# Reordering the first and last microseconds of a four-layer graph network: dummies, values, one bias transfer, one normalisation and the last sixteen products

## The chip, the cores and the metric

The kernel runs on all 8 cores of one Trainium2 chip, four on each of its two dies. Each core computes one of the eight batch elements on its own; nothing is exchanged. A core has five instruction streams that run side by side and meet only through semaphores: TensorE (PE in the profile; PEld is its weight load), VectorE (DVE), ScalarE (ACT), GpSimd (POOL) and SyncE (SP), which here only issues DMAs. The time counted is the device time of the slowest core, in microseconds.

## The reference

Four graph layers follow one another, each on `h = relu(layernorm(x))` and each added back to `x` (1024 nodes, 128 features). For the change only the first and the last matter:

```python
# layer 0: four heads of 32, attention in 8 chunks of 128 neighbours
scores = jnp.einsum('bhnd,bhjcd->bhnjc', q, kc) / sqrt(Dh)
scores = jnp.where(mask == 0, -10.0, jnp.clip(scores, -10.0, 10.0))
ctx = jnp.einsum('bhnjc,bhjcd->bhnd', softmax(scores), vc)      # v = x @ Wv.T + bv
out = layernorm(ctx @ Wo.T + bo + x) * gamma + beta
# layer 3: eight heads of 16
e = leaky_relu(e_src[..., :, None] + e_dst[..., None, :]) + softplus(beta) * log(adj + eps)
attn = softmax(where(adj > 0, e, -inf))
h = jnp.einsum('bhij,bhjf->bhif', attn, x_proj)
return x + h @ W_out.T
```

Layer 1 is a one-head layer of the kind of layer 3, layer 2 a four-head attention of the usual kind.

## The kernel before

**Head.** SP loads `x`, the four matrices of layer 0 (`wT`), then the eight chunks of the transposed adjacency (`edge`, 512 KB each, L315), then the other weights. ACT issues the load of `rows` (640 KB: the bias and scale rows, each copied to all 128 partitions, L993) as soon as `x` is there. While DVE and POOL compute the layer norm, PE has no work and multiplies the identity by itself 14 times (`keep_clock`, L449), so that its clock is not at the lower level when work comes. Then `first_projections` runs: it transposes `h` by halves (L443), computes keys and queries for both halves (L499), and last the values of all nodes (`project_values(0)`, L465). PE takes instructions in the order written, so the first scores (L531) stand behind the values.

Scores of layer 0 go by chunk: four products of 32 rows each (L531), then the mask added by products of `maskB` with the identity (L539), then ACT's exponential (L847), DVE's clip (L1141), and PE's sums and weighted values (L555). DVE's order at the start is: queries of half 0 (L1077), mask of chunk 0 (L1069), queries of half 1, values plus bias (L1063, which needs `rows`), masks of chunks 1 and 2, clip, mask of chunk 3, clip. POOL meanwhile applies the relu to `hn` (L366) and adds two bias rows (L368 and L369, both need `rows`).

**Tail.** Layer 3 has 8 heads in two groups `g` of four, and 8 chunks of neighbours `c`: 16 steps `n = 8 g + c`. In each step four tiles of 128x1024 weights are made, one for each head `k` of the group: `k` = 3 (and 2 in four of the steps) by ACT and then POOL (L429), the others by DVE in one instruction each (L1382). Two tables, `VECTOR_ORDER` and `POOL_ORDER`, say in which order. For the last two steps, 14 and 15, DVE takes head 0 of both, head 1 of both, head 2 of both; POOL makes head 3.

PE multiplies each tile by the values of its head. Head `k` writes PSUM partitions 32k to 32k+31, so it uses 32 of the array's 128 columns, and the four heads of a step stand next to each other in the program:

```python
for i in range(NH):            # two halves of 512 nodes, L764
    for h in range(4):
        last = mm(sums3[32 * h:32 * h + 32, i * HALF:(i + 1) * HALF], v3[:, c, 4 * g + h, :],
                  tile3(n, h)[:, i * HALF:(i + 1) * HALF], ...)
```

Before step 13 PE transposes the finished sums of the first group (L438). Between head 1 and head 2 of the last two steps DVE divides these by their row sums (`normalise(0, None)`, L1363 and L1365, with a wait of DVE for its own result behind each). When step 15 is done by halves, ACT copies the sums (L986), PE transposes (L443), DVE normalises group 1 (L1363, L1365), PE transposes again, ACT copies (L990), PE applies `W_out` (L465), DVE adds `x` (L1396) and SP stores.

## Time and profile before

| | |
|---|---|
| median of 3 runs (lowest, highest) | 303.5 us (303.24, 303.63) |
| the profiled execution | 303.49 us |
| its span on the slowest core (5) | 301.7 us |
| spans of the eight cores | 299.6 to 301.7 us |
| busy: PE, DVE, ACT, POOL | 85%, 80%, 68%, 52% |
| share of the chain that ended last: PE, DVE, ACT | 51%, 10%, 3% |

The span runs from a core's first instruction to its last; the device time lies 1.8 us above it. A busy share is the time in which an engine had something in work, averaged over very different stages; it does not say which engine a given stage waits for. That is read from the timeline of a stage, from what ended an engine's idle time there, and from the chain of work that ended last. PE's end times are modelled, so its rows are best read by their starts.

### The profile page before, as it was taken

How to read it: one execution, taken by the hardware profiler on the slowest of the kernel's cores; microseconds unless marked ns; L12 is line 12 of the kernel's file. 1: busy time of each engine (PE TensorE's matmuls, PEld its weight loads, DVE VectorE, ACT ScalarE, POOL GpSimd, SP SyncE). 2: the span in 40 equal slices, each digit the busy share in tenths (PEclk: the TensorE clock that was granted, in tenths of full speed). 3: DMA queues.
4: the chain of work that ended last, by engine and by line, in shares of the span. 5: the costliest groups of instructions: out<-in, count | busy, mean ns of one | idle time of the engine just before them, and what ended most of it. 6: DMA issues, size and time to landing. Idle time of an engine off the chain costs nothing.

```text
span 301.7 us, 5206 instructions; the slowest of 8 cores (299.6 to 301.7 us)
## 1 busy us (share of the span) xinstructions
PE 257.9 (85%) x2021; PEld 140.5 (47%) x2021; DVE 242.1 (80%) x431; ACT 204.1 (68%) x280; POOL 156.7 (52%) x96
## 2 busy tenths in 40 slices
PE   4979788999954859889799999999998499598885
PEld 4632121232222559847477777777765122122224
DVE  4487999889968388785899888888575999999953
ACT  1356767778676898155488787888413899879921
POOL 7462275947442500149999990000030379977950
PEclk9999999999999579999799999999999959777999
DMA  6995000000000010002430000000000000000001
GB/s 151 263 343 194 0 2 1 0 2 0 3 0 1 24 45 2 0 2 78 155 115 3 2 2 0 2 2 0 4 1 0 1 2 0 0 2 0 0 2 70
DMA packets 3912, 11.15 MB, mean 37 GB/s; under 512 B 688, under 2 KB 944, under 8 KB 3888
## 3 DMA queue, kind: packets, MB, share of 16 engines
q1 hardware_dynamic: 3600, 10.16, 10.7%
q10 hardware_dynamic: 288, 0.66, 0.9%
q8 instruction: 16, 0.26, 0.3%
q14 instruction: 8, 0.07, 0.1%
HBM read 10.29 MB, written 0.52 MB: 36 GB/s over the span
## 4 chain that ended last, share of the span: by engine, by line
PE 51%; DVE 10%; ACT 3%; issue 2%; POOL 0%; DVEq 0%; ACTq 0%; POOLq 0%
PE psum L443 11%; PE acc L766 8%; PE psum L628 7%; PE acc L648 6%; DVE ring L1382 3%; PE psum L616 3%; PE psum L459 3%; PE acc L616 2%; PE acc L759 2%; DVE tiles L1382 1%; PE psum L465 1%; PE psum L673 1%; PE psum L488 1%; PE psum L489 1%; PE psum L720 1%
## 5 line engine op out<-in xcount | busy, mean ns | idle before, releaser
L429 POOL TENSOR_TENSOR tiles<-tiles,edge 128x1024 f32<-128x1024 f32 x20 | 46.9, 2380 | 20.0 <-ACT tiles L971 20.0
L847 ACT ACTIVATE ring<-psum 128x1024 f32<-128x1024 f32 x32 | 31.2, 1023 | 18.0 <-PE psum L539 18.0
L345 POOL TENSOR_SCALAR rstd<-mv 128x4 f32<-128x4 f32 x10 | 2.5, 245 | 76.8 <-DVE mv L1040 76.8
L1280 DVE CUSTOM_DVE_ANT_0 ring<-psum,maskB 128x1024 f32<-128x1024 f32 x32 | 38.8, 1215 | 0.2 <-PE psum L628 0.2
L913 ACT ACTIVATE ring<-ring,small 128x1024 f32<-128x1024 f32 x32 | 36.7, 1146 | 2.9 <-DVE small L1280 2.9
L766 PE MATMUL acc<-tiles,v 128*32 128x512 f32 x128 | 34.0, 678 | 1.2 <-POOL tiles L429 1.2
L443 PE MATMUL psum<-ident,ring 128*128 128x128 f32 x256 | 33.9, 276 | 0.0
L395 POOL TENSOR_TENSOR xs<-xs,tC 128x512 f32<-128x512 f32 x13 | 20.1, 1548 | 26.2 <-DVE tC L1151 26.2
L443 PEld LDWEIGHTS psum<-ident,ring 128*128 128x128 f32 x256 | 29.9, 142 | 5.6 <-issue 1.5
L408 POOL TENSOR_SCALAR maskB<-v 128x1024 bf16<-128x1024 int32 x8 | 29.0, 3634 | 3.3 <-issue 1.3
L1382 DVE SCALAR_TENSOR_TENSOR ring<-psum,vn,edge 128x1024 f32<-128x1024 f32 x24 | 29.1, 1277 | 1.4 <-issue 0.7
L766 PE MATMUL acc<-ring,v 128*32 128x512 f32 x96 | 27.0, 725 | 1.1 <-DVE hT L1382 1.1
L1141 DVE TENSOR_SCALAR ring<-ring 128x1024 f32<-128x1024 f32 x26 | 23.1, 898 | 4.8 <-ACT ring L847 4.5
L628 PE MATMUL psum<-stacks 128*128 128x512 f32 x64 | 23.9, 460 | 1.9 <-DVE small L1280 1.0
L971 ACT ACTIVATE tiles<-tiles,vn 128x1024 f32<-128x1024 f32 x20 | 23.0, 1152 | 0.7
L555 PE MATMUL acc<-ring,ones 128*32 128x512 f32 x128 | 17.0, 605 | 6.9 <-DVE ring L1141 3.6
L648 PE MATMUL acc<-pair,vn 128*32 128x128 f32 x128 | 19.6, 278 | 0.2 <-ACT hT L921 0.2
L531 PE MATMUL psum<-kq 32*128 32x512 f32 x128 | 18.2, 639 | 0.8 <-ACT ring L847 0.8
L970 ACT ACTIVATE tiles<-pair,vn 128x1024 f32<-128x1024 f32 x16 | 18.2, 1139 | 0.0
L555 PE MATMUL acc<-ring,vn 128*32 128x512 f32 x128 | 16.8, 595 | 1.7 <-DVE tC L1151 1.7
L380 POOL TENSOR_SCALAR pair<-maskB 128x512 f32<-128x512 bf16 x6 | 15.9, 2647 | 2.4 <-DVE maskB L1069 2.4
L419 POOL TENSOR_TENSOR edge<-edge,mask 128x1024 f32<-128x1024 f32 x8 | 16.9, 2163 | 0.0
(244 smaller groups left out, 647.6 us busy)
## 6 DMA issues: line engine op xcount, KB each, us to landing
edge<-in_adjT SPq DMA_DIRECT2D x8, 512.0 KB, 12.8
v<-in_adj SPq DMA_DIRECT2D x8, 512.0 KB, 4.0
rows<-in_rows ACTq DMA_DIRECT2D x1, 640.0 KB, 9.4
xin<-in_x SPq DMA_DIRECT2D x2, 256.0 KB, 3.0
out<-xs SPq DMA_DIRECT2D x2, 256.0 KB, 2.1
wT<-in_matrices SPq DMA_DIRECT2D x1, 320.0 KB, 13.4
wT<-in_matrices SPq DMA_DIRECT2D x1, 256.0 KB, 5.0
w<-in_L_gnn_W SPq DMA_DIRECT2D x2, 64.0 KB, 12.9
```

Of the source, the lines that this page charges most:

```text
L408: pool.tensor_scalar(maskB[:, c, :], adj_stage[:, c % 2, :].bitcast(I32), 0.0, -BIG, ALU.is_equal, ALU.mult).then_inc(S["maskN_ready"], 1)
L429: pool.tensor_tensor(tile, tile, edge[:, n % T, :], ALU.mult).then_inc(S["p3_pool"], 1)
L443: last = nc.tensor.transpose(dst[:, t * P:(t + 1) * P], src[:, t * P:(t + 1) * P], ident[:])
L555: last = mm(acc[h * DH0:(h + 1) * DH0, k, :], lhs, ring[:, (2 * m + h // 2) % RING, (h % 2) * HALF:(h % 2 + 1) * HALF], start=True, stop=True)
L628: last = mm(slot[1 - w % 2][:, cs], qs[:, h, blk * P:(blk + 1) * P], ks[:, h, cs], start=True, stop=True)
L648: last = mm(acc[h * DH0:(h + 1) * DH0, blk // 4, blk % 4 * P:(blk % 4 + 1) * P], vn[:, c * P + h * DH0:c * P + (h + 1) * DH0], pT[(H0 * bl ...
L766: last = mm(sums3[32 * h:32 * h + 32, i * HALF:(i + 1) * HALF], v3[:, c, 4 * g + h, :], tile3(n, h)[:, i * HALF:(i + 1) * HALF], start=Fal ...
L847: go(ring[:, u % RING, :], slot[slot0(u)], ACT.Exp, scale=SCALE).then_inc(S["e0_done"], 1)
L913: go(ring[:, w % RING, :], ring[:, w % RING, :], ACT.Exp, scale=-1.0, bias=nm2[:, w:w + 1], accum_out=z2[:, w:w + 1]).then_inc(S["p2_ready ...
L1141: v.tensor_scalar(tile, tile, E_LO, E_HI, ALU.max, ALU.min).then_inc(S["p0_ready"], 1)
L1280: v.tensor_tensor_reduce(out=ring[:, w % RING, :], in0=slot[1 - w % 2], in1=maskB[:, w // H0, :], scale=-SCALE, scalar=-FLOOR, op0=ALU.add ...
L1382: v.scalar_tensor_tensor(out=tile3(n, k), in0=slot[k], scalar=c3[:, c, h:h + 1], in1=edge[:, c, :], op0=ALU.max, op1=ALU.mult).then_inc(S[ ...
```

## The change

Five edits, three in the head and two in the tail.

1. The dummies ahead of the first transposes go from 14 to 9.
2. The values of layer 0 are projected behind the scores of chunk 0 instead of ahead of them.
3. The load of `rows` moves from ACT's queue to SP's, behind the first chunk of `adjT` and ahead of the other seven.
4. DVE normalises the first group behind its last tile instead of behind the tiles of head 1.
5. PE's products of steps 14 and 15 are regrouped: first heads 0 and 1 of both steps, then heads 2 and 3 of step 14, then of step 15. The first part waits only for DVE's tile (15, head 1).

```diff
@@ SP
             for c in range(T):
                 sp.dma_start(edge[:, c, :].bitcast(I32), a["adjT"][c * P:(c + 1) * P, :]).then_inc(adjT_in[c], 16)
+                if c == 0:
+                    sp.dma_start(rows[:].rearrange("p r c -> p (r c)"),
+                                 a["rows"].broadcast_to((P, (A3_DST + 1) * P))).then_inc(S["rows_in"], 16)
@@ first_projections
                            start=True, stop=True).then_inc(S[done], 1)
-                project_values(0)
@@ layer0
                     scores(n)
+                    if n == 0:
+                        project_values(0)
@@ layer3, PE
+                def products(n, i, heads):
+                    g, c = n // T, n % T
+                    for h in heads:
+                        last = mm(sums3[32 * h:32 * h + 32, i * HALF:(i + 1) * HALF], v3[:, c, 4 * g + h, :],
+                                  tile3(n, h)[:, i * HALF:(i + 1) * HALF],
+                                  start=False, stop=(c == T - 1))
+                    return last
-                for n in range(CHUNKS3):
+                for n in range(CHUNKS3 - 2):
...
                     for i in range(NH):
-                        for h in range(4):
-                            last = mm(...)
+                        last = products(n, i, range(4))
+                    last.then_inc(S["pv3_done"], 1)
+
+                pe.wait_ge(S["p3_ready"], VECTOR_ORDER.index((CHUNKS3 - 1, 1)) + 1)
+                for n in range(CHUNKS3 - 2, CHUNKS3):
+                    for i in range(NH):
+                        products(n, i, (0, 1))
+                for n in range(CHUNKS3 - 2, CHUNKS3):
+                    pe.wait_ge(S["p3_ready"], VECTOR_ORDER.index((n, 2)) + 1)
+                    pe.wait_ge(S["p3_pool"], POOL_ORDER.index((n, 3)) + 1)
+                    for i in range(NH):
+                        last = products(n, i, (2, 3))
                         if n == CHUNKS3 - 1 and i == 0:
                             last.then_inc(S["pv3_done"], 1)
                     last.then_inc(S["pv3_done"], 1)
@@ PE, start
-            keep_clock(slot[0][:, 0:P], 14)
+            keep_clock(slot[0][:, 0:P], 9)
@@ ACT, start
-            act.wait_ge(S["x_in1"], 16)
-            act.dma_start(rows[:].rearrange("p r c -> p (r c)"),
-                          a["rows"].broadcast_to((P, (A3_DST + 1) * P))).then_inc(S["rows_in"], 16)
@@ layer3, DVE
-                    if (n, k) == (CHUNKS3 - 1, 1):
-                        v.wait_ge(S["on3_psum"], 1)
-                        link(normalise(0, None))
-                        v.sem_inc(S["on3_read"], 1)
+                v.wait_ge(S["on3_psum"], 1)
+                normalise(0, None).then_inc(S["on3_read"], 1)
```

The instruction order of PE at the start of the program, before; L449 are the dummies, L499 keys and queries, L465 the values, L531 and L539 the scores of a chunk and its mask:

```order
L449 MATMUL psum<-ident 128x128 x14
L443 MATMUL psum<-ident,hn 128x128 x8
L499 MATMUL psum<-hT,wT 128x512 x4
L465 MATMUL acc<-wT,hT 128x128 x8
L531 MATMUL psum<-kq 128x512 x4
L539 MATMUL psum<-maskB,identB 128x512 x4
```

and after the change, where the same lines are L452, L446, L502, L468, L533 and L541:

```order
L452 MATMUL psum<-ident 128x128 x9
L446 MATMUL psum<-ident,hn 128x128 x8
L502 MATMUL psum<-hT,wT 128x512 x4
L533 MATMUL psum<-kq 128x512 x4
L541 MATMUL psum<-maskB,identB 128x512 x4
L468 MATMUL acc<-wT,hT 128x128 x8
```

Eight small products have moved from ahead of the first eight products of the scores to behind them; nothing else has changed place.

PE in steps 14 and 15, before. `ring` tiles are heads 0 and 1, `hT` and `tC` are head 2 of step 14 and of step 15, `tiles3` is head 3:

```order
L766 MATMUL acc<-ring,v3 32x512 x2
L766 MATMUL acc<-hT,v3 32x512
L766 MATMUL acc<-tiles3,v3 32x512
L766 MATMUL acc<-ring,v3 32x512 x2
L766 MATMUL acc<-hT,v3 32x512
L766 MATMUL acc<-tiles3,v3 32x512
L766 MATMUL acc<-ring,v3 32x512 x2
L766 MATMUL acc<-tC,v3 32x512
L766 MATMUL acc<-tiles3,v3 32x512
L766 MATMUL acc<-ring,v3 32x512 x2
L766 MATMUL acc<-tC,v3 32x512
L766 MATMUL acc<-tiles3,v3 32x512
```

and after (the same line is L748):

```order
L748 MATMUL acc<-ring,v3 32x512 x8
L748 MATMUL acc<-hT,v3 32x512
L748 MATMUL acc<-tiles3,v3 32x512
L748 MATMUL acc<-hT,v3 32x512
L748 MATMUL acc<-tiles3,v3 32x512
L748 MATMUL acc<-tC,v3 32x512
L748 MATMUL acc<-tiles3,v3 32x512
L748 MATMUL acc<-tC,v3 32x512
L748 MATMUL acc<-tiles3,v3 32x512
```

The sixteen products are the same. Before, each four in a row were of four different heads; now no more than two neighbours differ in their head.

DVE's order at the same place goes from this (L1382 makes a tile, L1363 and L1365 are the normalisation)

```order
L1382 SCALAR_TENSOR_TENSOR ring<-psum,vn,edge 128x1024 x6
L1363 RECIPROCAL vn<-psum 128x32
L1365 TENSOR_TENSOR hn<-psum,vn 128x8x64
L1382 SCALAR_TENSOR_TENSOR hT<-psum,vn,edge 128x1024
L1382 SCALAR_TENSOR_TENSOR tC<-psum,vn,edge 128x1024
```

to this:

```order
L1400 SCALAR_TENSOR_TENSOR ring<-psum,vn,edge 128x1024 x6
L1400 SCALAR_TENSOR_TENSOR hT<-psum,vn,edge 128x1024
L1400 SCALAR_TENSOR_TENSOR tC<-psum,vn,edge 128x1024
L1381 RECIPROCAL vn<-psum 128x32
L1383 TENSOR_TENSOR hn<-psum,vn 128x8x64
```

Both tiles of head 2 now come directly behind those of head 1.

## Rows read from the trace of the kernel before

**Rows 1.** Spans of the dies: us from first to last instruction, mean granted clock.
```profile
die 0 (median of its cores): 300.1 us, clock 0.936
die 1 (median of its cores): 301.5 us, clock 0.937
```

**Rows 2.** Chain that ended last, core 5: start us, us, what.
```profile
287.47 0.28 DVE vn L1363
...
288.68 1.30 DVE hT L1382
...
290.02 3.69 PE acc L766 x32
```

**Rows 3.** Timeline of PE, same place: start us, us, engine line op.
```profile
288.31 0.60 PE L766 MATMUL acc<-ring,v 128*32 128x512 f32 x2
...
291.76 0.60 PE L766 MATMUL acc<-ring,v 128*32 128x512 f32 x2
...
293.05 0.60 PE L766 MATMUL acc<-ring,v 128*32 128x512 f32 x2
```

**Rows 4.** Timeline of POOL and of DVE, same place.
```profile
274.54 16.44 POOL L429 TENSOR_TENSOR tiles<-tiles,edge 128x1024 f32<-128x1024 f32 x7 [1.78 <-ACT tiles L971]
...
289.88 1.28 DVE L1382 SCALAR_TENSOR_TENSOR tC<-psum,vn,edge 128x1024 f32<-128x1024 f32 x1
294.28 0.26 DVE L1363 RECIPROCAL vn<-psum 128x16 f32<-128x16 f32 x1 [3.13 <-PE psum L443]
```

**Rows 5.** Timeline of PE, layer 3's row factors (four products, then two).
```profile
235.37 1.14 PE L720 MATMUL psum<-tB,ident 32*128 32x512 f32 x8 [0.40 <-DVE v L1355]
236.33 1.02 PE L720 MATMUL acc<-tB,ident 32*128 32x512 f32 x4
```

**Rows 6.** Timeline of PE, the head, core 5.
```profile
4.41 5.01 PE L449 MATMUL psum<-ident 128*128 128x128 f32 x28 [4.41 <-POOL pick_q L359]
9.26 1.04 PE L443 MATMUL psum<-ident,hn 128*128 128x128 f32 x8
10.73 3.67 PE L499 MATMUL psum<-hT,wT 128*128 128x512 f32 x8 [0.43 <-ACT hT L812]
14.24 1.95 PE L465 MATMUL acc<-wT,hT 128*128 128x128 f32 x16
16.11 1.14 PE L531 MATMUL psum<-kq 32*128 32x512 f32 x8
17.19 1.04 PE L539 MATMUL psum<-maskB,identB 128*128 128x512 bf16 x4
...
22.07 1.06 PE L555 MATMUL acc<-ring,ones 128*32 128x512 f32 x8 [0.96 <-DVE ring L1141]
```

**Rows 7.** Timeline of DVE and of POOL, the head, core 5.
```profile
7.57 1.11 DVE L1054 TENSOR_SCALAR hn<-xin,mv,rstd 128x128 f32<-128x128 f32 x4 [0.23 <-POOL rstd L346]
...
16.22 1.23 DVE L1063 TENSOR_TENSOR vn<-acc,rows 128x1024 f32<-128x1024 f32 x1 [0.96 <-PE acc L465]
17.36 2.84 DVE L1069 TENSOR_SCALAR maskB<-edge 128x1024 bf16<-128x1024 int32 x2
...
14.11 2.63 POOL L368 TENSOR_TENSOR hn<-hn,rows 128x1024 f32<-128x1024 f32 x1 [0.94 <-DMA rows<-in_rows]
16.69 2.36 POOL L369 TENSOR_TENSOR xin<-xin,rows 128x1024 f32<-128x1024 f32 x1
```

**Rows 8.** The same of core 0: a mask, and POOL's first addition.
```profile
14.45 2.68 DVE L1069 TENSOR_SCALAR maskB<-edge 128x1024 bf16<-128x1024 int32 x1
...
14.22 2.35 POOL L368 TENSOR_TENSOR hn<-hn,rows 128x1024 f32<-128x1024 f32 x1
```

**Rows 9.** DVE's masks (L1069) in the head: ns min/median/max, who waited.
```profile
L1069 DVE TENSOR_SCALAR maskB<-edge x8: 680/686/2243, 13.8 to 36.7; 128x1024 bf16<-128x1024 int32 x8
```

**Rows 10.** Dummies (L449), core 0, then core 5: stretch, busy (passes), granted clock.
```profile
8.00:9.00 1.00, 1.00 (x6) 1.00 (x6) 1.00 0.97 276
...
8.00:9.00 1.00, 1.00 (x11) 1.00 (x10) 1.00 0.82 245
```

More of the change, by code:

```diff
@@ L764, in layer3 @@
                     for i in range(NH):
-                        for h in range(4):
-                            last = mm(sums3[32 * h:32 * h + 32, i * HALF:(i + 1) * HALF], v3[:, c, 4 * g + h, :],
-                                      tile3(n, h)[:, i * HALF:(i + 1) * HALF],
-                                      start=False, stop=(c == T - 1))
+                        last = products(n, i, range(4))
[9 more added lines that the diff above has]
+                        last = products(n, i, (2, 3))
                         if n == CHUNKS3 - 1 and i == 0:
```

## The prediction

> **What bounds the kernel now.** I read the spans of the cores first. The two dies differ by 1.4 us at the same mean clock [rows 1], and the profiled execution took 303.49 us against a median of 303.5, so I work on core 5, the slowest, and add what changes to 303.49. On this kernel a difference under 0.2% (0.6 us) can't be told from no change.
>
> Then the chain that ended last, from its end. The last sixteen products on PE wait for a DVE tile (hT, head 2 of step 14) that ended at 289.97; DVE began it only at 288.68 because it normalised the first group between 287.47 and then [rows 2]. PE's timeline shows the other side: the last passes of step 13 began at 288.31 [rows 3], and the next product at 290.02 [rows 2]. So DVE bounds this place for 1.2 us, and PE from 290.02 on.
>
> Last the head. There every engine waits in turn, so I looked at the rows of PE, DVE and POOL side by side, and at how long the same DVE instruction takes under different neighbours [rows 6 to 9].
>
> **How PE's steps count in the tail.** A product of 512 columns in f32 leaves two passes: 16 products are x32 in the chain [rows 2]. The four heads of a step use different columns of the array, and their passes start together. From 291.76 to 293.05 are three starts, so one lasts 0.43 us [rows 3]; two steps of four heads are 8 such starts, 3.43 us. What I need is how long a start lasts when only two heads stand side by side. The nearest rows are layer 3's row factors: eight passes of four products, and behind them four passes of two products, which use half of the array's rows. The four passes took 1.02 us, the eight took 1.14 [rows 5]. Half the work side by side is hardly shorter. This is of row groups, and step 14 and 15 use column groups, but both run concurrently in fours, so I take 0.43 us for a start of two heads too.
>
> **Tail, normalisation moved.** DVE's tiles (14, head 2) and (15, head 2) come 1.21 us earlier (288.68 minus 287.47): they end at 288.76 and 289.95 instead of 289.97 and 291.16 [rows 2, 4]. The normalisation then ends at about 291.2. DVE's next work began at 294.28 after 3.13 us of idleness [rows 4], and PE needs the result only before its transposes behind that, so it is hidden. If nothing else were changed, PE would go on at 288.74 (288.31 plus 0.43), do step 14 until 290.46, and then wait for POOL's tile (15, head 3), which ends at 290.98 (274.54 plus 16.44) [rows 4]. Step 15 would begin at 291.03 instead of 291.76: 0.73 us gained. POOL is late next, and the regrouping doesn't touch it.
>
> **Tail, regrouped.** Heads 0 and 1 of both steps are ready at 287.47, so PE takes them at 288.74: 8 products, 16 passes, two at a time, 8 starts. The program's next product is head 2 of step 14, whose columns are free and whose tile is there (288.76). I let it start beside the last pair of heads 0 and 1, at 288.74 plus 7 x 0.43 = 291.74. Its group has 8 starts again, and the last is at 291.74 plus 7 x 0.43 = 294.75. Before it was 293.05 [rows 3]. So the last start comes 1.70 us later. POOL's tile (290.98) is there long before. What follows is unchanged in instructions and in order, so the end moves by the same 1.70. The bounds: without the one shared start it is 2.13; if the two groups ran side by side as fours do, PE would only wait for POOL and gain the 0.73 above. I take plus 1.70, because an instruction of heads 2 and 3 stands behind eight of heads 0 and 1 in the one stream.
>
> The page "TensorE: Matmul & The Clock Gate" of the Trainium skill (Part 3, The mechanism) says that matmuls start and end strictly in program order and that only weight loads are pulled ahead; by that rule the tail costs the 1.70. The page "TensorEngine Tiling (Array Packing)" of the same skill (Key Properties) says that different tiles of the array can execute weight loads and matmuls in parallel, which read alone would give the minus 0.73. The rows show concurrent starts only of direct neighbours, which agrees with both.
>
> **Head, dummies.** A dummy is two passes. In the stretch from 8 to 9 us core 0 makes 6 and core 5 makes 11 [rows 10]: core 5 was at the faster of two paces already, core 0 not yet (the granted clock's column says 1.00 for both, so I trust the pace, and read it as the levels of 1.2 and 2.4 GHz). At the slow pace a product takes 0.43 us, so nine end at about 8.3. The first transpose could then start at 8.3 instead of 9.26, and the second half of `hn` is there at 8.68 [rows 6, 7]. Keys and queries start 1.47 later as before (10.73 minus 9.26), at 9.8: 0.95 earlier on core 5, up to 1.9 on cores that stayed slow for longer.
>
> **Head, values.** They stood for 1.87 us between the last projection and the first scores (16.11 minus 14.24). With both edits the first scores start at 13.3 instead of 16.11: 2.8 us earlier.
>
> **Why little of that arrives.** The weighted sums of chunk 0 (L555, 22.07) wait for DVE, not for scores [rows 6]. DVE's order is values, mask 1, mask 2, clip, mask 3, clip. The values on PE now come behind the scores and their mask products, at 13.3 + 1.08 + 1.04 = 15.4 at the latest; DVE begins to add the bias 1.98 behind their start as before (16.22 minus 14.24), at 17.4 instead of 16.22, and ends at 18.6. So mask 1 can begin at 18.6 instead of 17.36. But before, it was no use to begin so early: masks 1 and 2 took 2.84 us together, where the median is 0.69 each, and mask 1 alone 2.24 [rows 7, 9]. POOL's addition L369 ran until 19.05, and the mask ended half a microsecond behind it; on core 0 mask 0 took 2.68 under L368 in the same way [rows 8]. A mask beside one of these two POOL instructions waits for its end. POOL's pair takes 4.94 us from 14.11 and starts when `rows` has landed (idle 0.94 for the DMA). The relu before it comes about 1 us earlier now, but the landing decides. Before, mask 1 ended at 19.6 (17.36 plus 2.24). Now it ends at the later of 18.6 + 0.69 = 19.3 (DVE) and the landing plus 5.6 (POOL, and half a microsecond behind it): at most 0.3 us is gained of 2.8, as the instructions from mask 1 to L555 are the same.
>
> **Head, `rows` moved.** Ahead of the end of `rows` stand the same bytes as before, 512 KB of adjT chunk 0 and its own 640 KB; only their share changes from side by side to one after the other. `rows` no longer shares with chunk 1, so it may land a little earlier (0.7 at most, the 13.2 us that lets POOL follow its relu directly, as on core 0 with its start at 14.22), or up to 1 us later if one queue with one source row moves slower than two. Chunk 0's mask needs its transfer at about 12.6, and that comes earlier. Chunks 1 to 7 have the same bytes ahead. SP has nothing else to issue that anyone waits for, and ACT loses one issue in an idle stretch. Together I take minus 0.2 for the head on core 5; the bounds are minus 2.8 (the whole of it arrives) and plus 1.0.
>
> **Sum.** 303.49 + 1.70 - 0.20 = 305.0 us. Its own range is 304.1 to 305.6 (the head between minus 1.1 and plus 0.4, as the cores' paces differ).
>
> **Rivals.**
> Pairs run beside each other (20%). If PE lets heads 2 and 3 pass while heads 0 and 1 are busy, the tail gains 0.73: 303.49 - 0.73 - 0.20 = 302.6. For it: all four column groups are free to work at once. Against: eight instructions of the first pair are ahead in one stream.
> The head arrives in full (4%): DVE and POOL turn out not to bind, minus 2.8 with the tail's plus 1.7 gives 302.4. Against: mask 1 ended behind POOL on core 5 and mask 0 on core 0.
> The head gets slower too (12%). Either `rows` lands 1 us later behind chunk 0, which pushes POOL, mask 1 and L555: 303.49 + 1.70 + 1.0 = 306.2. Or, with five dummies fewer, a core is still at the lower level in its projections, whose eight passes of 0.43 would take up to 3.4 us more. It decides from 0.3 us on, where DVE's 19.3 passes the 19.6 of before; half of the 3.4 would put mask 1 at 21.0, 1.4 us later: 306.6.
> Regrouping costs about half of what I say, say 0.8, because more than one start is shared (4%): 303.49 + 0.8 - 0.2 = 304.1.
> The forecast itself has 60%.
>
> **Range and chances.** From parallel pairs' 302.6, a little below it, to a little above the own range, where only the slower head lies outside: 302.4 to 306.0. Faster by over 0.2% is the rival of parallel pairs and the full head, 23%. Within 0.2% are the lower part of the half-cost case and the edges of the others, 7%. Slower is the rest, 70%.
>
> **What would show it.** In the changed profile the products of heads 0 and 1 of steps 14 and 15 should begin about 0.4 us behind the last start of step 13, two at a time every 0.43 us for 3.4 us, and heads 2 and 3 should only then begin, with the last start some 6.0 us behind the first. If four start together there, the forecast is wrong by 2.4 us and the time is below 303. DVE should go through its last eight tiles without a gap. In the head the first scores should start near 13.3, mask 1 should end between 19.3 and 19.7 and close behind POOL's L369, and L555 near 21.8. If L555 is before 21, POOL was no bound.

## The result: 1% slower, more than twice what was predicted

The changed kernel took 307.1 us (median of 4 runs, 306.38 to 308.82), the kernel before 303.56 beside it. The ratio is 1.0106, 95% interval 1.0056 to 1.0156. The forecast was 305.0 with a range up to 306.0: the sign was right and the size was not. (Times below are medians of all runs unless said otherwise; each ratio leaves out the runs in which a whole die was disturbed, one of the changed kernel's four.)

The profiled execution took 308.82 us. Spans and mean granted clock of its cores, which answer [rows 1]:

```profile
core 1: 302.0 us, clock 0.936
...
core 5: 300.6 us, clock 0.936
core 6: 302.6 us, clock 0.942
core 7: 307.0 us, clock 0.927
die 0 (median of its cores): 301.9 us, clock 0.936
die 1 (median of its cores): 301.7 us, clock 0.936
```

One core alone sets the time in this execution; in the others two or three cores stand well above the rest. Before, the eight spans lay within 2.1 us; now they lie within 6.4. Two questions follow: what moved all cores, and what moved core 7.

**The tail, core 5.** PE's timeline, which answers [rows 3] and the x32 of [rows 2]:

```profile
286.76 0.60 PE L748 MATMUL acc<-ring,v 128*32 128x512 f32 x2
...
287.18 2.32 PE L748 MATMUL acc<-ring,v 128*32 128x512 f32 x10
288.91 0.62 PE L748 MATMUL acc<-hT,v 128*32 128x512 f32 x1
...
289.32 0.60 PE L748 MATMUL acc<-ring,v 128*32 128x512 f32 x2
...
290.65 0.59 PE L748 MATMUL acc<-tC,v 128*32 128x512 f32 x1
...
291.94 0.59 PE L748 MATMUL acc<-tC,v 128*32 128x512 f32 x1
```

Heads 0 and 1 (`ring`) begin alone, two at a time. But head 2 (`hT`), with head 3 beside it, comes in at 288.91, while heads 0 and 1 still make starts until 290.18: in these four starts four products run together, and behind them the four starts of `tC` have only heads 2 and 3. The last start of step 13 (286.76) and the last of all (291.94) are 5.17 us apart, on each of the eight cores. Before it was 4.74 (288.31 to 293.05, [rows 3]). The tail thus lost 0.43 us, not 1.70. Nothing but PE's own order held head 2 back: its tile ended at 287.12 (first row below), and POOL's tile of step 14, which PE also waits for, near 287.1 (last row: seven tiles in a row, the last of them is step 15's). DVE went through its tiles as forecast, with the normalisation behind them and hidden ([rows 4] before):

```profile
285.85 1.27 DVE L1400 SCALAR_TENSOR_TENSOR hT<-psum,vn,edge 128x1024 f32<-128x1024 f32 x1
287.04 1.27 DVE L1400 SCALAR_TENSOR_TENSOR tC<-psum,vn,edge 128x1024 f32<-128x1024 f32 x1
288.24 0.35 DVE L1381 RECIPROCAL vn<-psum 128x32 f32<-128x32 f32 x1
...
273.00 16.44 POOL L432 TENSOR_TENSOR tiles<-tiles,edge 128x1024 f32<-128x1024 f32 x7 [1.56 <-ACT tiles L992]
```

**The head, core 7.** The timelines of DVE, POOL and PE, which answer [rows 6, 7]:

```profile
13.08 2.82 DVE L1087 TENSOR_SCALAR maskB<-edge 128x1024 bf16<-128x1024 int32 x1
...
13.01 2.34 POOL L371 TENSOR_TENSOR hn<-hn,rows 128x1024 f32<-128x1024 f32 x1
...
13.94 1.14 PE L533 MATMUL psum<-kq 32*128 32x512 f32 x8
15.95 1.04 PE L541 MATMUL psum<-maskB,identB 128*128 128x512 bf16 x4 [0.87 <-DVE maskB L1087]
16.83 1.95 PE L468 MATMUL acc<-wT,hT 128*128 128x128 f32 x16
...
20.69 1.04 PE L541 MATMUL psum<-maskB,identB 128*128 128x512 bf16 x4 [0.85 <-DVE maskB L1087]
23.10 1.94 PE L557 MATMUL acc<-ring,ones 128*32 128x512 f32 x8 [1.37 <-DVE ring L1159]
24.81 1.89 PE L557 MATMUL acc<-ring,vn 128*32 128x512 f32 x8
26.63 1.14 PE L533 MATMUL psum<-kq 32*128 32x512 f32 x8
```

Read it from the top. Mask 0 took 2.82 us beside POOL's first addition and ended at 15.90. PE's mask products waited for it, and the values (L468) stand behind them, so everything from there is 0.9 us late. That is the first cost, and of the eight cores only core 7 paid it here: on the others mask 0 took 0.68 to 0.91 us. The second is in the last rows: eight passes of L557 took 1.94 us, where core 5's took 1.06. The windows of core 7, then of core 5, show why (busy time and passes of each engine, then PE's granted clock):

```profile
22.00:24.00 2.00, 0.90 (x8) 0.24 (x12) 2.00 (x4) 1.28 (x2) 1.47 (x1) 0.78 0.52 150
24.00:26.00 2.00, 2.00 (x16) 0.35 (x8) 1.67 (x3) 0.87 (x2) 1.12 (x1) 0.50 0.84 303
...
22.00:24.00 2.00, 1.57 (x16) 0.42 (x16) 2.00 (x4) 1.04 (x2) 2.00 (x1) 1.00 0.94 313
24.00:26.00 2.00, 2.00 (x15) 0.62 (x12) 1.60 (x2) 0.79 (x2) 0.46 (x1) 1.00 0.92 265
```

Core 7 worked at the lower level, 1.2 GHz, from 23.1 to 26.5; cores 1, 2 and 6 did so from 21.2, 21.4 and 21.8 on, for 3.4 us each. There the third scores began 3.4 to 3.5 us behind the first L557 instead of 1.86. Before, no core was at the lower level between 20 and 28. PE's gaps ahead of the fall are 0.85 and 1.37 us; core 5 has the same gaps and stayed at 2.4 GHz, so the gaps by themselves do not decide a fall. That filling them prevents it is shown by experiment below.

The same happened once more, where layer 0 ends. PE's windows of core 7 and of core 5:

```profile
92.00:94.00 2.00, 2.00 (x11) 2.00 (x11) 0.07 (x1) 1.57 (x2) 0.00 (x0) 0.50 0.00 0
...
88.00:90.00 2.00, 1.15 (x10) 1.18 (x11) 1.56 (x5) 2.00 (x3) 0.70 (x1) 1.00 0.00 0
```

On cores 6 and 7 the clock was low there (90.0 to 93.4, 91.4 to 94.8), and from the last weighted sums to layer 1's first transpose they took 5.1 and 5.2 us, the others 3.6.

Core 7 ended 6.4 us behind core 5. By milestones on PE: 0.7 at the first weighted sums, 1.7 in the stretch at 23 us, 1.6 at the end of layer 0, and 2.4 in the rest, nearly all of it in the later layers, which was not followed further.

The mean of the eight cores says where the head's loss lies. At the first weighted sums it is nothing: 22.01 us against 22.05. From there to the start of the last weighted sums (L557) of layer 0 the four cores that were low took 64.1 to 64.3 us, the other four and all eight of before 62.4 to 62.6; the mean is now 0.86 us late (85.40 against 84.54). The low stretches of cores 6 and 7 behind it add 0.39. With the tail's 0.43 that makes 1.68 of the 1.77 us by which the mean span of this execution is longer than before (302.33 against 300.56). So, on average, the changed kernel's head loses its time in stretches at the lower level, not ahead of the first weighted sums.

### The profile page after: what moved, and what is told of

It is laid out like the page before. It is cut to its first block, busy times and chain, and to the rows that moved or that the text cites. A ratio compares the mean times of both kernels' runs of the same rounds, so it can differ in the third digit from the quotient of the medians.

```text
span 307.0 us, 5185 instructions; the slowest of 8 cores (300.6 to 307.0 us)
## 1 busy us (share of the span) xinstructions
PE 262.6 (86%) x2011; PEld 142.5 (46%) x2011; DVE 242.4 (79%) x431; ACT 203.7 (66%) x280; POOL 156.7 (51%) x96
## 4 chain that ended last, share of the span: by engine, by line
PE 50%; DVE 6%; ACT 4%; POOL 3%; issue 2%; DVEq 0%; ACTq 0%; POOLq 0%
PE psum L446 11%; PE acc L748 8%; PE psum L632 6%; PE acc L652 6%; PE psum L620 3%; POOL tiles L432 3%; PE psum L462 3%; PE acc L620 2%; PE psum L468 1%; PE acc L772 1%; PE psum L677 1%; PE psum L491 1%; ACT tiles L991 1%; PE psum L492 1%; PE psum L724 1%
## 5 line engine op out<-in xcount | busy, mean ns | idle before, releaser
L748 PE MATMUL acc<-tiles,v 128*32 128x512 f32 x128 | 34.5, 685 | 1.2 <-POOL tiles L432 1.2
L446 PE MATMUL psum<-ident,ring 128*128 128x128 f32 x256 | 34.3, 278 | 0.0
L446 PEld LDWEIGHTS psum<-ident,ring 128*128 128x128 f32 x256 | 30.1, 143 | 5.6 <-ACT ring L934 1.2
L748 PE MATMUL acc<-ring,v 128*32 128x512 f32 x96 | 27.4, 738 | 0.0
L1159 DVE TENSOR_SCALAR ring<-ring 128x1024 f32<-128x1024 f32 x26 | 23.1, 899 | 5.2 <-ACT ring L868 4.9
L557 PE MATMUL acc<-ring,ones 128*32 128x512 f32 x128 | 17.9, 633 | 7.3 <-DVE ring L1159 4.1
L557 PE MATMUL acc<-ring,vn 128*32 128x512 f32 x128 | 17.6, 624 | 1.7 <-DVE tC L1169 1.7
L533 PE MATMUL psum<-kq 32*128 32x512 f32 x128 | 18.2, 640 | 0.0
```

What stands on the lines that cost most here:

```text
L446: last = nc.tensor.transpose(dst[:, t * P:(t + 1) * P], src[:, t * P:(t + 1) * P], ident[:])
L557: last = mm(acc[h * DH0:(h + 1) * DH0, k, :], lhs, ring[:, (2 * m + h // 2) % RING, (h % 2) * HALF:(h % 2 + 1) * HALF], start=True, stop=True)
L1159: v.tensor_scalar(tile, tile, E_LO, E_HI, ALU.max, ALU.min).then_inc(S["p0_ready"], 1)
```

## The experiments

Two numbers are given for each: the ratio with its interval, and the mean shift, which is the mean span of all cores in the compared runs less that of the kernel before on the same chip. The device time is that of the slowest of eight cores, so it mixes how much all cores move and how far one stands out; the mean shift is the first alone. For the changed kernel it is about plus 1.9 us (302.4 against 300.5). The rest is the outlier: 3.5 us by the medians, 3.2 by the ratio.

### Head and tail apart

**Head alone** (edits 1 to 3).

> The three head edits alone (nine dummies, values behind the first scores, rows on SP behind adjT's first chunk), the tail as before. Theory A (the head costs the time, by a lower TensorE clock): the time is 2.3 to 3.5 us above before, some cores show granted clock at half level between 21 and 27 us, and only those have their third scores 3.4 us behind the first weighted sums instead of 1.9. Theory B (the head is worth nothing, minus 0.2, and the excess over before comes from the tail): within 0.5 us of before.

306.14 us, ratio 1.0089 (1.0052 to 1.0126), mean shift +1.2.

**Tail alone** (edits 4 and 5).

> The two tail edits alone, the head as before. Theory A (measured on the changed kernel: from the last start of step 13 to the last start of step 15 5.17 us instead of 4.74): 0.4 us slower than before, not to be told from no change. Theory B (my forecast, pairs never overlap): 1.7 us slower. Theory C (the excess of the changed kernel is in the tail): 3 us slower.

304.16 us, ratio 1.0024 (1.0012 to 1.0037), mean shift +0.5. By the ratios 2.7 and 0.7 us make 3.4 beside 3.2 for both together, well within the intervals: the two add, and the head that was forecast as a small gain is three quarters of the loss.

### The tail

**Normalisation last, nothing else.**

```diff
-                    if (n, k) == (CHUNKS3 - 1, 1):
-                        v.wait_ge(S["on3_psum"], 1)
-                        link(normalise(0, None))
-                        v.sem_inc(S["on3_read"], 1)
+                v.wait_ge(S["on3_psum"], 1)
+                normalise(0, None).then_inc(S["on3_read"], 1)
```

> Only the first group's normalisation moves behind the last tile; products in fours as before. Working of the forecast: the last start comes 0.73 us earlier, bound by POOL's tile of step 15, time 0.7 us faster. Rival (PE waits for something else): no change.

303.1 us, ratio 0.9984 (0.997 to 0.9999), mean shift -0.5. Last start to last start is 4.17 us instead of 4.74 on every core. PE's timeline, core 5:

```profile
289.36 0.62 PE L766 MATMUL acc<-ring,v 128*32 128x512 f32 x2
...
290.42 0.62 PE L766 MATMUL acc<-ring,v 128*32 128x512 f32 x2 [0.42 <-POOL tiles L429]
```

The DVE wait is gone and the wait for POOL has taken its place, as forecast. Edit 4 is a gain of half a microsecond.

**Regrouping, nothing else.**

> Only the regrouping; the normalisation stays between head 1 and head 2. If PE looks some products ahead of blocked ones, heads 2 and 3 come in beside heads 0 and 1 only when their tiles are there (1.2 us later than in the changed kernel): last start 12 starts of 0.43 behind the last of step 13 or a little more, 0.4 us slower than before. If the normalisation's place mattered to the pairs, 1 us slower or more.

304.25 us, ratio 1.0019 (1.0003 to 1.0036), mean shift +0.3. The distance is 5.17 us, the same as with both edits: in this order PE does not need head 2 before 288.9, so the earlier tile buys nothing. Edit 5 costs 0.43 on the old order of DVE and 1.0 on the new one.

**Pairs step by step**: heads 0 and 1 of step 14, heads 2 and 3 of step 14, then step 15, with the normalisation last.

```diff
+                for n in range(CHUNKS3 - 2, CHUNKS3):
+                    pe.wait_ge(S["p3_ready"], VECTOR_ORDER.index((n, 1)) + 1)
+                    for i in range(NH):
+                        products(n, i, (0, 1))
+                    pe.wait_ge(S["p3_ready"], VECTOR_ORDER.index((n, 2)) + 1)
+                    pe.wait_ge(S["p3_pool"], POOL_ORDER.index((n, 3)) + 1)
+                    for i in range(NH):
+                        last = products(n, i, (2, 3))
```

> The kernel before with the tail alone changed in another way: the first group is normalised last, and PE takes heads 0 and 1 of step 14, then its heads 2 and 3, then the same for step 15, each pair behind its own wait. Theory (PE starts products of free columns although up to four products of busy columns stand ahead of them): the pairs of a step run beside each other, the last starts come as with the normalisation alone moved (303.1), time 302.7 to 303.5. Rival of strict order: each step takes 7 starts instead of 4, the last start comes 1.7 us later, time 304.6 or more.

302.97 us, ratio 0.9983 (0.9958 to 1.0008), mean shift -0.6, distance 4.15 to 4.17. Timelines of PE and then of DVE, core 6:

```profile
288.68 0.60 PE L744 MATMUL acc<-ring,v 128*32 128x512 f32 x2
...
289.10 0.60 PE L744 MATMUL acc<-ring,v 128*32 128x512 f32 x2
289.19 0.59 PE L744 MATMUL acc<-hT,v 128*32 128x512 f32 x1
...
289.53 0.60 PE L744 MATMUL acc<-ring,v 128*32 128x512 f32 x2
289.61 0.59 PE L744 MATMUL acc<-hT,v 128*32 128x512 f32 x1
...
287.76 1.28 DVE L1399 SCALAR_TENSOR_TENSOR hT<-psum,vn,edge 128x1024 f32<-128x1024 f32 x1
```

Head 2 starts at 289.19, 0.15 us behind the end of its tile on DVE (287.76 plus 1.28), although six passes of heads 0 and 1 that stand ahead of it in the program start only then, until 290.39. So products of free columns did pass products of busy ones, and "PE takes instructions in the order written", as the section on the kernel before has it, does not hold for them. In the changed kernel head 2's tile had ended at 287.12 (core 5), and head 2 still began only at 288.91; on all eight cores it began when ten of the sixteen passes of heads 0 and 1 had started and six were left. Both fit an engine that looks past six unstarted passes but not past eight; that is an inference from these two orders, and nothing between was run. With four products ahead nothing is lost, with eight the first four starts have two heads only. 4 alone, 4 shared and 4 alone are 12 starts of 0.43 us where fours need 8. The Trainium skill ("TensorE: Matmul & The Clock Gate", Part 3, The mechanism) has matmuls start strictly in program order. That disagrees with these rows, and the measurement decides.

### The head, one edit at a time

**Nine dummies** (edit 1).

> Only the dummies go from 14 to 9. Theory A1: PE's order and so its idle stretches are almost as before; within 0.5 us of before. Rival (the dummies kept the clock): 1.5 us or more slower, with the half level in the projections or at 20 to 28 us.

303.26 us, ratio 1.0001 (0.9982 to 1.002), mean shift -0.2. The first weighted sums of chunk 0 came 0.9 us earlier (mean of the cores 21.12 against 22.05), and no core was low at 20 to 28. Mask 0 was long on one core only, where before it was on seven: PE's projections, and so DVE's mask, now come ahead of POOL's addition. At the start of the last weighted sums of layer 0 the lead was still 0.9 us, at the end of the profiled execution 0.6, and over the twelve runs 0.2; where it goes was not traced.

**`rows` on SP** (edit 3).

> Only the load of rows moves behind adjT's first chunk. It lands at 10.8 to 14.0 us (before 12.4 to 14.0). With 14 dummies POOL's relu ends at 13.1 to 14.5 us, so that only the cores whose rows were late gain: within 0.4 us of before. Theory A2 (early rows stall mask 0 and delay all behind it): 1 us slower.

303.22 us, ratio 0.9997 (0.9988 to 1.0006), mean shift 0.0. Nothing; mask 0 was long on all eight cores.

**Values behind the mask products** (edit 2).

> Only the values of layer 0 move behind the first scores; 14 dummies, rows on ACT. Theory A1 (moving PE's work forward opens an idle stretch between the values and mask 1, in which the clock falls on some cores): most of the head's 2.7 us is here, 1.5 to 2.7 us slower, with cores at the half level between 21 and 28 us. Theory A2 (the early rows, which start POOL's additions ahead of mask 0, cost it): no change here.

307.2 us, ratio 1.0117 (1.0099 to 1.0135), mean shift +2.8. This edit alone costs as much as the whole change. Timelines of core 7:

```profile
13.66 2.67 DVE L1070 TENSOR_SCALAR maskB<-edge 128x1024 bf16<-128x1024 int32 x1
...
13.44 2.34 POOL L368 TENSOR_TENSOR hn<-hn,rows 128x1024 f32<-128x1024 f32 x1
...
16.39 1.04 PE L538 MATMUL psum<-maskB,identB 128*128 128x512 bf16 x4 [0.73 <-DVE maskB L1070]
17.26 1.95 PE L465 MATMUL acc<-wT,hT 128*128 128x128 f32 x16
```

Mask 0 was long on seven of eight cores before, too; there PE had the values to do meanwhile. With the values behind it the wait is bare. The first weighted sums start at 23.74 on average, 1.7 later than before. I had expected cores at the lower level between 21 and 28, and there was none: this kernel is late before it gets there.

### The two causes, taken away one by one

**Values between the scores and the mask products of chunk 0.** The only change is one call:

```diff
+                    if n == 0:
+                        project_values(0)
                     if half == 0:
                         pe.wait_ge(S["mask0_ready"], c + 1)
```

> The kernel before with one move: the values of layer 0 are projected between the four score products of chunk 0 and the four mask products of chunk 0, so that they run on PE while mask 0 is awaited. Theory (the values cost only because they stand behind products that wait for the stalled mask 0): the values start on PE 1.1 us behind the first score product, DVE adds their bias earlier than in the kernel with the values behind the mask products, mask 1 ends by 20.2 and the first weighted sums start at 21.5 to 22.7 as before; the time is 303.0 to 303.9. Rival (any move of the values behind the scores costs, since DVE gets them later): first weighted sums near 23, time 305 or more.

304.02 us, ratio 1.0015 (0.9992 to 1.0039), mean shift +0.5. Core 3, PE and DVE:

```profile
16.07 2.05 PE L465 MATMUL acc<-wT,hT 128*128 128x128 f32 x16
17.96 1.03 PE L540 MATMUL psum<-maskB,identB 128*128 128x512 bf16 x4
...
14.13 2.68 DVE L1070 TENSOR_SCALAR maskB<-edge 128x1024 bf16<-128x1024 int32 x1
```

The mask is as long as ever and PE is busy meanwhile. 2.8 us of mean shift became 0.5. Two things changed at once: PE's wait for the mask is covered, and the values, which DVE needs ahead of mask 1, come earlier by the 1.0 us of the mask products. The next kernel parts the two.

**Values behind, and POOL waits for mask 0** ahead of its two additions.

```diff
+            pool.wait_ge(S["mask0_ready"], 1)
             pool.wait_ge(S["rows_in"], 16)
```

> The kernel with the values behind the mask products of chunk 0 (307.2 us), and POOL waits for mask 0 ahead of its two additions of bias rows. Theory (DVE's mask 0 stalled because POOL's addition ran beside it, and all else stands behind it): mask 0 takes 0.7 us and ends near 14.7 instead of 16.1 to 17.0, PE's values start near 16 instead of 17.0 to 18.0, POOL's pair ends near 19.7, and the first weighted sums start near 22.5 instead of 23.3 to 24.2; time 305.8 to 306.6. Rival (the length of mask 0 is its own, or does not decide): first weighted sums stay at 23.3 or later and the time at 307.

308.97 us, ratio 1.0142 (1.0103 to 1.0181), mean shift +2.9. Mask 0 took 0.68 to 0.70 us on every core, which shows that POOL's additions were what lengthened it, and the first weighted sums came 0.6 us earlier (23.12). So of edit 2's 1.7 us at that point the stalled mask is 0.6; the other 1.1 is that DVE gets the values later, and the nine dummies' 0.9 make up for most of that in the changed kernel. But the time did not fall: now four cores were low from 22.9 to 24.1 on. DVE's mask and then a window of core 4:

```profile
14.56 0.68 DVE L1071 TENSOR_SCALAR maskB<-edge 128x1024 bf16<-128x1024 int32 x1
```

```profile
24.00:26.00 2.00, 2.00 (x12) 0.43 (x8) 2.00 (x3) 0.46 (x1) 1.67 (x1) 0.50 0.68 277
```

I had expected 22.5 there and 305.8 to 306.6 in all: the stall was right and its worth too high.

**The same with eight dummies ahead of the scores of chunk 1**, where PE waits for the mask and the exponential.

```diff
+                    if n == 1:
+                        keep_clock(slot[2][:, 0:P], 8)
                     scores(n)
```

> The kernel before with the values behind the mask products of chunk 0, POOL waiting for mask 0 ahead of its two additions, and eight dummies on PE between the values and the scores of chunk 1. With the first alone the time was 307.2 us (ratio 1.0117), with the first two 309.0 (1.0142) and half of the cores at the lower clock level at 23 to 27 us. Theory (stall and clock are the two causes, and taking away only one left room for the other): mask 0 takes 0.7 us, no core is at the lower level between 20 and 28 us, chunk 0's first weighted sums start at about 22.9 on average, because the values are still about 1.2 us later than before, and the third scores 1.86 us behind them; time 304.0 to 305.0, mean span of the cores 0.5 to 1.3 above before. Rival (a third cost): time 306 or more without a low stretch there.

305.49 us, ratio 1.0052 (1.0034 to 1.007), mean shift +1.9. No core was low at 20 to 28. Core 4 again:

```profile
24.00:26.00 2.00, 2.00 (x20) 0.44 (x12) 2.00 (x4) 1.54 (x3) 1.29 (x1) 1.00 0.99 315
```

Eight dummies are worth 3.5 us of device time by the medians, 2.7 by the ratios and 1.0 in the mean shift, at the cost of 0.15 us in the first weighted sums (23.27). I expected a mean shift of 0.5 to 1.3 and it was 1.9: the values' own delay is left (first weighted sums 1.2 us behind the kernel before), and four cores were low at 87 to 95.

**The changed kernel with the eight dummies.**

> The changed kernel with eight further dummy products (1.8 us) between the values and the scores of chunk 1. Theory A1 (the idle stretch drops the clock): no core at the half level between 20 and 28 us, time about 304 us, 0.4 to 1 above before. If the clock is not the cause: 306 to 307 us as the changed kernel, or more by what the dummies delay.

305.46 us, ratio 1.0072 (1.0049 to 1.0095), mean shift +1.3. No core was low at 20 to 28; mask 0 was long on three. The time is 1.5 us above the 304 that I expected, so the low stretch at 20 to 28 is not the whole cause.

**The changed kernel with the dummies and POOL's wait.**

> The kernel after with eight dummies between the values and the scores of chunk 1 (305.46 us), and POOL waits for mask 0 ahead of its additions. Theory (the head's loss has two causes, the stalled mask 0 on some cores and the lower clock level at 21 to 25 us on others, and both are taken away here): no mask 0 over 1 us, no core at the lower level between 20 and 28 us, all eight cores within the spans that the undisturbed cores had, time 304.0 to 304.8, of which 0.6 is the tail's. Rival (a third cost is left in the head): 305.3 or more.

304.56 us (median of the ten compared runs), ratio 1.0047 (1.0021 to 1.0072), mean shift +0.7, of which the tail alone is 0.5. No mask over 0.91 us, no low stretch at 20 to 28. That median is as expected, the spread is not: in 4 of the 10 compared runs one or two cores stood at 304.4 or above. In the trace three cores were low at 86 to 93.

**And ten dummies around the last weighted sums of layer 0.**

```diff
+                keep_clock(slot[0][:, 0:P], 6)
                 values(CHUNKS0 - 1)
+                keep_clock(slot[0][:, 0:P], 4)
```

> The kernel after with eight dummies ahead of the scores of chunk 1, POOL's wait for mask 0 (these two gave 304.4 in the profiled run, and in 4 of 10 runs one core at 304.4 us), and six dummies ahead of the last weighted sums of layer 0 and four behind them, in idle stretches of PE of 1.2 and 0.9 us. Theory (PE's idleness there lets its clock fall at 86 to 95 us, so the projections behind it take twice their time on the cores whose stretch falls so): no core is at the lower level between 84 and 95 us, the time from the last weighted sums to the first transpose of layer 1 is 3.5 to 3.7 us on every core and not 5.1 to 5.5 on two, no core ends above 303.5, time 303.3 to 304.3. Rival (the extra low stretch has nothing to do with those idle stretches): cores at 5.1 to 5.5 us as before it, single cores near 304.4, time 305 to 306.3.

303.84 us, ratio 0.9999 (0.9978 to 1.002), mean shift +0.4; the highest of 96 spans was 302.8. PE's timeline of core 6, which had been low there in the kernel above, and then a window of it:

```profile
82.41 1.60 PE L453 MATMUL psum<-ident 128*128 128x128 f32 x12
...
86.47 1.16 PE L453 MATMUL psum<-ident 128*128 128x128 f32 x8
87.68 0.46 PE L588 MATMUL psum<-wT,xs 128*128 128x128 f32 x2
```

```profile
88.00:90.00 2.00, 2.00 (x21) 1.98 (x19) 0.58 (x3) 2.00 (x3) 0.00 (x0) 1.00 0.00 0
```

No core was low between 84 and 95, and every core took 3.6 us from the last weighted sums to the transpose. With 18 dummies and one wait the whole of the head's loss is gone: the mean shift that is left is the tail's. The ten dummies took the outliers away with the low stretches (none in 12 runs, against 4 in 10 on another chip), which ties the two together. A low stretch there does not always make one: in the trace of the kernel above the three cores that had it ended at 301.6 to 302.6.

### Versions meant to be faster

**Nine dummies at the start, normalisation last, pairs step by step, and the ten dummies at the end of layer 0**, values where they were.

> The kernel before with nine dummies in the head, the first group normalised last, PE taking the pairs of heads step by step in the tail, and ten dummies around the last weighted sums of layer 0. Nine dummies alone gave 0.2 us off the mean span of the cores, the tail 0.55 off. Theory (the parts add, and the filler takes away the extra low stretches at 86 to 95 us): mean span 0.7 to 0.8 below before, time 302.3 to 302.9, ratio 0.996 to 0.998. Rival (the filler delays the last sums or moves a low stretch elsewhere): 303.3 or more.

302.39 us, ratio 0.9952 (0.9932 to 0.9973), mean shift -1.2, more than the 0.8 that its parts promised. It beats both kernels.

**POOL's additions moved into layer 0**, normalisation last.

```diff
+                if m == 1:
+                    pool.wait_ge(S["rows_in"], 16)
+                    pool.tensor_tensor(blocks(hn[:]), blocks(hn[:]), repeat(rows[:, BO0, :], T), ALU.add)
+                if m == 4:
+                    pool.tensor_tensor(blocks(xin[:]), blocks(xin[:]), ...
```

> The kernel before with the first group normalised last (that alone: ratio 0.998, mean span 0.53 below before), and POOL's two additions of bias rows taken out of the head into layer 0, one behind the second of POOL's partial sums and one behind the fifth. Theory (masks 0 and 1 are lengthened to 2.2 to 2.8 us only by those additions): both masks take 0.7 us, mask 1 ends near 18 instead of 19.0 to 20.2, the first weighted sums of chunk 0 start near 20.5 to 21 instead of 21.5 to 22.7, and the time is 301.8 to 302.6 unless the earlier start only brings a low clock stretch. Rival (something else, clip or exponential, sets chunk 0's weighted sums, or the additions stall DVE as much inside layer 0): no gain beyond norm last, 303.1 or more.

308.99 us, ratio 1.0166 (1.0143 to 1.0188), mean shift +5.3: the worst of all. The head did what was expected (masks 0.69 us, first weighted sums at 21.40). Then, on core 4, the timelines of DVE, POOL and PE, and a window:

```profile
30.62 2.44 DVE L1107 TENSOR_TENSOR pair<-w,rows 128x128 f32<-128x128 f32 x1
...
30.50 2.41 POOL L395 TENSOR_TENSOR hn<-hn,rows 128x1024 f32<-128x1024 f32 x1
...
37.51 1.93 PE L557 MATMUL acc<-ring,ones 128*32 128x512 f32 x8 [4.39 <-DVE ring L1140]
```

```profile
38.00:42.00 4.00, 4.00 (x20) 0.91 (x16) 4.00 (x7) 1.23 (x2) 3.87 (x2) 0.50 0.00 0
```

A DVE instruction of 0.28 us now lay beside the addition and took 2.44. PE's wait there grew from 2.23 to 4.39, and the clock was low for 6.8 us instead of 3.4 on six cores. Ahead by 0.6 us at the first weighted sums, the kernel was 4.7 us behind at the last (91.5 against 86.8 on average).

### Together

The mean shift is over the compared runs. The rest is of the eight cores of each profiled execution: the mean start of the first weighted sums, and counts of cores. "Low" counts cores with PE at the lower level in that stretch.

| kernel | mean shift | first weighted sums | mask 0 over 1.05 us | low 20-28 | low 84-95 |
|---|---|---|---|---|---|
| before | 0 | 22.05 | 7 | 0 | 0 |
| changed | +1.9 | 22.01 | 1 | 4 | 2 |
| head alone | +1.2 | 22.21 | 2 | 3 | 4 |
| nine dummies | -0.2 | 21.12 | 1 | 0 | 0 |
| `rows` on SP | 0.0 | 22.04 | 8 | 0 | 1 |
| values behind | +2.8 | 23.74 | 8 | 0 | 3 |
| values between | +0.5 | 22.34 | 7 | 0 | 2 |
| values behind, POOL waits | +2.9 | 23.12 | 0 | 4 | 3 |
| the same, filled | +1.9 | 23.27 | 0 | 0 | 4 |
| changed, filled | +1.3 | 22.17 | 3 | 0 | 2 |
| changed, filled, POOL waits | +0.7 | 21.86 | 0 | 0 | 3 |
| the same, filled twice | +0.4 | 21.80 | 0 | 0 | 0 |

Over all traces, 11 of 32 cores were low at 20 to 28 in the four kernels with the values behind the mask products and nothing to fill the gaps, 0 of 32 in the four with the eight dummies, and 0 of 80 in the ten with the values elsewhere.

## Why the prediction missed, step by step

- **Tail, normalisation moved: right.** Forecast 0.73 gained, and 0.57 was found (4.74 to 4.17), with POOL late next as said.
- **Tail, regrouped: right sign, mis-sized.** The term of 1.70 measured 0.43. The step that failed is "I let it start beside the last pair": I let one start be shared and four were. I had counted 15 starts from the first of heads 0 and 1 to the last of all; there are 12. The listed rival "costs about half" (4%) was the one that came true here, for the very reason it gives, at 0.43 and not its 0.8. The 0.43 us for a start of two heads was right.
- **Head, first scores: right, on the early side.** 13.2 to 14.2, against 13.3.
- **Why little of that arrives: right as a sum, for another reason.** Mask 1 ended at 19.0 to 20.6, mean 19.55, inside the forecast 19.3 to 19.7, and the first weighted sums did not move (22.01 against 22.05). But on core 5 POOL had ended at 18.82 and mask 1 (the first of the two in the second row) only at 19.97: DVE's own chain behind the values was the later of the two bounds, not POOL's additions.

```profile
16.46 2.36 POOL L372 TENSOR_TENSOR xin<-xin,rows 128x1024 f32<-128x1024 f32 x1
...
19.29 1.29 DVE L1087 TENSOR_SCALAR maskB<-edge 128x1024 bf16<-128x1024 int32 x2
```

- **Head, the sum of minus 0.2: wrong, and this is the step that failed.** It measured 2.7. The sum ended at L555, the first weighted sums, and took all behind it as unchanged. Up to there it was right; the loss lies behind it. I asked what each engine waits for, but not what the new waits do to PE: two gaps of 0.85 and 1.37 us between 19 and 23 had no term, and behind them the clock fell on four cores, at 1.6 to 1.8 us each. The second thing without a term is what the values now stand behind. I priced them by where they end and by who reads them, and set nothing for PE's wait for mask 0, though I had the row for it, mask 0 of 2.68 us [rows 8]. That wait was 0.9 us on core 7 here, and it is 0.6 us on the mean of the cores with edit 2 alone.
- **The rival "the head gets slower too" (12%)** named the lower level, but in the projections and because of the dummies. Nine dummies alone cost nothing and no core was low. The place was 21 to 27 us, and only kernels with edit 2 were low there. That 306.6 lies near the 307.1 is luck. Edit 2 alone had no core low there in its trace, so how much edits 1 and 3 add to the fall is open; no two of the three were run as a pair.
- **The range.** Its top added one outcome of the head to the tail. What it left out is that the time is the slowest of eight cores: a stretch at the lower level that strikes some cores puts its full price on the time, and such a stretch changes where the later ones fall.

What stays open is this. Which of two cores with the same gaps falls to the lower level (cores 5 and 7 above) was not settled, nor where the nine dummies' earlier start is lost. Since taking the mask stall away let more cores fall, the two costs cannot be given separate prices in the time; only together they make the head's loss.

## What to carry to other kernels

Before moving work behind another instruction of an in-order engine, look at what that instruction waits for: work placed ahead of a stalled wait is its cover. Where an engine's clock depends on its being busy, price each gap that a reordering opens, and fill it with dummies where nothing else fits; here 18 of them and one wait of POOL took the ratio from 1.0106 to 0.9999. On many cores judge a change by the mean of the core spans as well as by the slowest: the mean told edits of half a microsecond apart with 12 runs, and the distance between mean and slowest told when one stretch struck single cores.

## What the hardware showed that was not expected

- PE started products of free column groups while six passes of busy columns stood unstarted ahead of them in its stream, on every core of the six kernels with edit 5; with eight ahead the columns stayed idle, in the changed kernel for up to 1.8 us after their tile had ended.
- One-input DVE instructions beside POOL's addition of 128x1024 f32 went from 0.69 to 2.2 to 2.8 us, and a two-input one of 128x128 from 0.28 to 2.44. The Trainium skill ("GPSIMD Engine Reference", 1. Specifications) has both engines share their interfaces to SBUF, with contention for DVE instructions of certain modes or with two inputs. The trace agrees for the two-input one; in which mode the one-input masks ran, no row shows. The slowed instruction ended 0.15 to 0.6 us behind the end of POOL's.
- Gaps of PE of 0.85 and 1.37 us, 2.4 us apart, preceded falls to 1.2 GHz at 21 to 24 us, on some cores and not on others.
